# Column groups of the TensorE array for three products of the delta rule and for the heads' turn

## The chip, the cores and the metric

The kernel runs on one core of one Trainium2 chip, as one program in one launch. The metric is the device time of that program in microseconds. The core has five engines that run their own instruction streams and meet at semaphores: TensorE (PE), VectorE (DVE), ScalarE (ACT), GpSimd (POOL) and SyncE (SP), which issues the DMAs.

## The reference

The reference is a network of two layers over x of shape (B=2, T=2048, D=128). Each of its four parts is added to x and normalised.

1. A memory attention: a decayed linear recurrence in chunks of 64 tokens.
2. An attention of 8 heads of 64, whose value and output projections mix 5 experts by gates. For each head: scores, softmax, product with the values, and the mix by the output gates.
3. A mixer of 4 heads of 32: three short convolutions make q, k, v; a delta rule runs over chunks of 32 tokens; a convolution of several scales, a gate and an output projection follow.
4. A routed layer of 8 experts.

The two that the change touches, cut to what matters:

```python
scores = jnp.einsum('bhid,bhjd->bhij', q * scale, k)
probs = jax.nn.softmax(scores, axis=-1)
attn = jnp.einsum('bhij,bhjd->bihd', probs, v)
...
u = attn @ vc          # attn: the solved triangular system of a chunk (32 x 32)
w = attn @ kbc
def step(S, x):
    qi, ki, ui, wi = x
    a_loc = jnp.einsum('bhcd,bhed->bhce', qi, ki) * incl_lower
    ui = ui - wi @ S
    oi = qi @ S + a_loc @ ui
    S = S + jnp.einsum('bhcd,bhcv->bhdv', ki, ui)
    return (S, oi)
```

## The kernel before, in words

The stages run one after the other: `memory_attention`, `attention_inputs`, `attention_heads`, `attention_output`, the mixer's (`turned_inputs`, `mixer_projections`, `delta_rule`, `multi_scale`, `mixer_output`), and the routed layer. Tokens are cut into tiles of 128 (NI = 16 for each of the two sequences of the batch). In each stage each engine has an instruction order written out by hand, and semaphore counts tie them together.

**attention_heads** goes over 16 pairs of sequence and head in a loop. A head has four blocks of 512 queries (QB, NQB), each with 8 steps of two key tiles. In a step PE makes the products for the row maxima of queries to come (L613), scores (L630, L631) and values (L642, added up in `ps_o`, transposed: two halves of 64 rows by 512 queries); ACT takes the exponential (L730); DVE reduces the maxima (L781) and adds part of the probabilities (L786 to L796), POOL adds the others (L888). At the end of a block DVE joins the two sums (L801), adds their halves (L806: `sums`), and ACT copies the product into `o_t`. Then comes PE's **turn** (L646 to L653), 12 steps after the block's start: for each of the four query tiles i one product with `o_t`'s 128 columns as weights and `fold2` as the moving 64 columns (L651; it also folds the two halves into one), and one with `sums`' 128 columns as weights and a column of ones (L652). DVE takes the reciprocal (L811) and normalises into `o_n` (L814); POOL multiplies `o_n` by the output gates of five experts (L902) and adds this to `zo` (L909; for the first head of a sequence it writes `zo` at once, except in its last block).

**delta_rule** first makes all chunks' triangular systems, which DVE solves for the first group of four tiles and POOL for the other three (`solve`); the solved blocks go through DRAM and come back as block-diagonal matrices `bd` by DMA (`load_bd`, waits on `solved` and on `uw_done`). Then PE goes over 16 tiles, each of four chunks of 32 tokens, both sequences b and four heads h side by side:

```python
for i in range(NI):
    chunk(i, 0)
    if i + 1 < NI:
        prepare(i + 1)
    chunk(i, 1)
    chunk(i, 2)
    if i + 1 < NI:
        values(i + 1)
    chunk(i, 3)
    outputs(i)
```

`prepare` turns k, k beta and v beta (L1611) and couples q with k (L1594); `values` makes u (L1627) and w (L1631) of a tile from `bd`; `chunk` makes w S (L1641), q S (o, L1646, added up in `ps_o`) and, when DVE has made `ui` (L1744), k ui (s, L1649, added up in `ps_s` over all chunks). DVE multiplies `ps_s` by the block-diagonal mask `heads` into `state` (L1747), which the next chunk needs. So the state is 128 x 128 with four blocks of 32 x 32 on its diagonal and zeros elsewhere. `outputs` adds the local part (L1658), and DVE's `expand` (L1735) spreads the couplings over `at` after its part of chunk 1. L1594, L1631, L1641 and L1658 have weights of 32 columns at a `tile_position` (0, 32 g), which puts them into one of four column groups of the array. The products are fp32, which PE takes as two records of weight load and matmul each; those of the heads at L613, L630 and L631 are one record.

Of the kernel before, what the change touches and what calls it, by code (L numbers as in the profile page):

```python
# [18 lines left out]
P = 128  # L19
# [8 lines left out]
H, DH, E, SEL = 8, 64, 5, 2  # L28
# [411 lines left out]
def attention_heads(nc, space, kept, lay, zo_dram, w_q, w_k):  # L440
# [15 lines left out]
    QT = QB // P  # L456
# [25 lines left out]
    sum_d, sum_p, sums = sb("sum_d", [P, 2, QB]), sb("sum_p", [P, 2, QB]), sb("sums", [P, QB])  # L482
    o_t = sb("o_t", [P, QB])
# [4 lines left out]
    fold2 = sb("fold2", [P, DH])  # L488
    zo = kept.big[:, 0:NI * E * DH].rearrange("p (i e k) -> p i e k", i=NI, e=E)

    ps_s, ps_mp = ps("ps_s", [P, 2, 2, QB]), ps("ps_mp", [P, 2, QB])
# [50 lines left out]
    with space.block() as whole:  # L542
# [33 lines left out]
        def _(pe):  # L576
# [69 lines left out]
            def turn(head, qb):  # L646

                pe.wait_ge(o_copied, BEGUN + NQB * head.n + qb + 1)
                pe.wait_ge(d_added, BEGUN + DADDS * (NQB * head.n + qb + 1))
                for i in range(QT):  # L650
                    pe.matmul(turned_o[:, i, 0:DH], o_t[:, i * P:(i + 1) * P], fold2[:], start=True, stop=True)  # L651
                    last = pe.matmul(turned_o[:, i, DH:DH + 1], sums[:, i * P:(i + 1) * P], kept.ones[:, 0:1], start=True, stop=True)  # L652
                last.then_inc(o_turned, 1)  # L653

            def body(before, this, after):
# [754 lines left out]
def delta_rule(nc, space, kept, lay, nt_dram, xt_dram):  # L1410
# [56 lines left out]
    def chunk_of(i, c):  # L1467
        return slice(i * P + c * CH, i * P + (c + 1) * CH)

    def group_of(c):  # L1470
        return slice(c * CH, (c + 1) * CH)
# [18 lines left out]
    with space.block() as block:  # L1490
# [99 lines left out]
        def _(pe):  # L1590
# [29 lines left out]
            def values(i):  # L1620
                s = i % 2
                pe.wait_ge(bd_loaded[i % 2], BEGUN + 16 * NC * (i // 2 + 1))
                pe.wait_ge(t_copied, BEGUN + B * (i + 1))
                for b in range(B):
                    for h in range(MH):
                        cols = group_of(h)
                        pe.matmul(ps_t[b][:, U_AT, cols], bd[s][:, b * MH + h, :], b_tok[:, b, 1, cols], start=True, stop=True)  # L1627
                for b in range(B):
                    for h in range(MH):
                        cols = group_of(h)  # L1630
                        last = pe.matmul(ps_t[b][cols, W_AT, :], b_tok[:, b, 0, cols], bd[s][:, b * MH + h, :], start=True, stop=True,  # L1631
                                         tile_position=(0, h * MD))
                last.then_inc(uw_done, 1)

            def chunk(i, c):
                s, rows, n = i % 2, group_of(c), NC * i + c
                if c == 0:
                    pe.wait_ge(uw_copied, BEGUN + i + 1)
                for b in range(B):
                    pe.wait_ge(state_made, BEGUN + B * (n - 1) + b + 1) if n else pe.wait_ge(made, BEGUN + MASKS)  # L1640
                    pe.matmul(ps_w[b][rows, 0, :], w[s][:, b, rows], state[:, b, :], start=True, stop=True,  # L1641
                              tile_position=(0, c * CH)).then_inc(ws_done, 1)
                if c == 0:
                    pe.wait_ge(o_kept, BEGUN + i)
                for b in range(B):
                    pe.matmul(ps_o[:, 0, b, rows], state[:, b, :], q[:, b, chunk_of(i, c)], start=c == 0 and b == 0, stop=False)  # L1646
                for b in range(B):
                    pe.wait_ge(ui_made, BEGUN + B * n + b + 1)
                    pe.matmul(ps_s[b][:, 0, :], k_tok[s][rows, b, :], ui[s][rows, b, :], start=n == 0, stop=True, skip_group_check=True,  # L1649
                              tile_position=(c * CH, 0)).then_inc(s_done, 1)  # L1650

            def outputs(i):
                s = i % 2
# [770 lines left out]
```

## Time and profile before

| what | value |
|---|---|
| median of 3 runs | 3166.97 us (3162.84 to 3171.18) |
| profiled execution | 3172.62 us |
| its span | 3170.9 us |
| its mean granted TensorE clock | 0.849 |
| PE busy in the span | 2538.9 us (80%) |
| DVE, POOL, ACT busy | 2051.6, 1465.3, 954.7 us |
| instructions | 36532 |

The profile is one execution. A row of a timeline gives the start and the length of instructions in us, the engine, the line, the tiles out<-in, weights and moving shape, and xcount for so many alike in a run; in brackets, where there is any, the idle time ahead of it and what ended it. Ends of matmuls are modelled, so the distance between starts says more than a length. A granted clock of 1.00 is 2.4 GHz, 0.50 is 1.2 GHz.

### The profile page before, as it was taken

How to read it: one execution, taken by the hardware profiler on the slowest of the kernel's cores; microseconds unless marked ns; L12 is line 12 of the kernel's file. 1: busy time of each engine (PE TensorE's matmuls, PEld its weight loads, DVE VectorE, ACT ScalarE, POOL GpSimd, SP SyncE). 2: the span in 40 equal slices, each digit the busy share in tenths (PEclk: the TensorE clock that was granted, in tenths of full speed). 3: DMA queues.
4: the chain of work that ended last, by engine and by line, in shares of the span. 5: the costliest groups of instructions: out<-in, count | busy, mean ns of one | idle time of the engine just before them, and what ended most of it. 6: DMA issues, size and time to landing. Idle time of an engine off the chain costs nothing. (4 is left out here: it accounts for less than half of the span.)

```text
span 3170.9 us, 36532 instructions
## 1 busy us (share of the span) xinstructions
PE 2538.9 (80%) x10939; PEld 1398.2 (44%) x10939; DVE 2051.6 (65%) x2698; ACT 954.7 (30%) x1501; POOL 1465.3 (46%) x858
## 2 busy tenths in 40 slices
PE   6439999999999999999999966855999797854172
PEld 5214444444444444444444444323888643323072
DVE  3478887888879987878878823463222374875234
ACT  3214444344434443344334312221111001421052
POOL 1035778777777777777777531013800000000403
PEclk9859999999999999999999967986555598875596
DMA  1100000000000000000000021004100000000412
GB/s 55 29 7 1 1 1 2 1 1 1 1 1 17 17 1 1 1 1 1 2 1 0 9 83 40 0 0 90 28 20 21 5 0 8 0 0 0 123 47 70
DMA packets 105863, 54.40 MB, mean 17 GB/s; under 512 B 49457, under 2 KB 100335, under 8 KB 105711
## 3 DMA queue, kind: packets, MB, share of 16 engines
q1 hardware_dynamic: 103663, 48.26, 5.7%
q0 software_dynamic: 2048, 4.20, 0.4%
q8 instruction: 86, 1.41, 0.2%
q14 instruction: 66, 0.54, 0.1%
HBM read 27.12 MB, written 20.97 MB: 15 GB/s over the span
## 5 line engine op out<-in xcount | busy, mean ns | idle before, releaser
L781 DVE TENSOR_REDUCE attention_heads_m_parts<-attention_heads_ps_mp 128x2 f32<-128x1024 f32 x512 | 624.4, 1219 | 253.9 <-PE attention_heads_ps_mp L613 251.0
L730 ACT ACTIVATE attention_heads_probs<-attention_heads_ps_s 128x1024 f32<-128x1024 f32 x512 | 524.4, 1025 | 820.6 <-PE attention_heads_ps_s L631 815.0
L642 PE MATMUL attention_heads_ps_o<-attention_heads_probs,attention_heads_v 128*64 128x512 f32 x2048 | 509.0, 619 | 0.0
L630 PE MATMUL attention_heads_ps_s<-attention_heads_qhh,attention_heads_khl 128*128 128x512 f32 x1024 | 463.6, 453 | 0.5 <-ACT attention_heads_probs L730 0.5
L631 PE MATMUL attention_heads_ps_s<-attention_heads_qlm,attention_heads_kh 128*128 128x512 f32 x1024 | 411.2, 402 | 0.0
L888 POOL TENSOR_TENSOR attention_heads_sum_p<-attention_heads_sum_p,attention_heads_probs 128x1024 f32<-128x1024 f32 x128 | 355.7, 2779 | 13.0 <-ACT attention_heads_probs L730 1.0
L613 PE MATMUL attention_heads_ps_mp<-attention_heads_khl,attention_heads_qhh 64*128 64x512 f32 x512 | 259.9, 508 | 80.7 <-DVE attention_heads_m_parts L781 78.9
L902 POOL TENSOR_TENSOR attention_heads_pool_tmp<-attention_heads_o_n,keep_o 128x1280 f32<-128x1280 f32 x58 | 137.7, 2374 | 333.8 <-DVE attention_heads_o_n L814 333.8
L796 DVE TENSOR_TENSOR attention_heads_sum_d<-attention_heads_sum_d,attention_heads_probs 128x1024 f32<-128x1024 f32 x128 | 287.1, 2243 | 1.6
L613 PEld LDWEIGHTS attention_heads_ps_mp<-attention_heads_khl,attention_heads_qhh 64*128 64x128 f32 x512 | 95.5, 187 | 419.8 <-DVE attention_heads_m_parts L781 297.1
L630 PEld LDWEIGHTS attention_heads_ps_s<-attention_heads_qhh,attention_heads_khl 128*128 128x128 f32 x1024 | 194.1, 190 | 152.9 <-issue 101.0
L613 PE MATMUL attention_heads_ps_mp<-attention_heads_kh,attention_heads_qhh 64*128 64x512 f32 x512 | 259.7, 507 | 0.0
L642 PEld LDWEIGHTS attention_heads_ps_o<-attention_heads_probs,attention_heads_v 128*64 128x64 f32 x2048 | 127.0, 139 | 249.9 <-issue 248.4
L631 PEld LDWEIGHTS attention_heads_ps_s<-attention_heads_qlm,attention_heads_kh 128*128 128x128 f32 x1024 | 196.5, 192 | 24.1
L909 POOL TENSOR_TENSOR big<-big,attention_heads_pool_tmp 128x1280 f32<-128x1280 f32 x58 | 194.2, 3348 | 4.6
L888 POOL TENSOR_TENSOR attention_heads_sum_p<-attention_heads_probs 128x1024 f32<-128x1024 f32 x64 | 180.1, 2815 | 27.3 <-ACT attention_heads_probs L730 27.3
L875 POOL TENSOR_TENSOR attention_heads_v<-attention_heads_v,attention_heads_pool_tmp 128x1024 f32<-128x1024 f32 x64 | 187.9, 2936 | 5.0
L801 DVE TENSOR_TENSOR attention_heads_sum_d<-attention_heads_sum_d,attention_heads_sum_p 128x1024 f32<-128x1024 f32 x64 | 151.1, 2361 | 41.8 <-POOL attention_heads_sum_p L888 40.9
L873 POOL TENSOR_TENSOR attention_heads_pool_tmp<-xv,gate_v 128x1024 f32<-128x1024 f32 x64 | 138.6, 2166 | 2.7 <-POOL attention_heads_v L873 2.2
L1167 POOL COPY big<-turned_inputs_x_n 128x256 f32 x32 | 13.4, 420 | 271.9 <-DVE turned_inputs_x_n L1121 271.9
L1744 DVE TENSOR_TENSOR delta_rule_ui<-delta_rule_ps_w,delta_rule_u 32x128 f32<-32x128 f32 x128 | 35.2, 286 | 145.2 <-PE delta_rule_ps_w L1641 138.4
L651 PE MATMUL attention_heads_ps_x<-attention_heads_fold,attention_heads_o_t 128*128 128x64 f32 x512 | 112.0, 303 | 14.4 <-DVE attention_heads_sums L806 8.2
(350 smaller groups left out, 3996.3 us busy)
## 6 DMA issues: line engine op xcount, KB each, us to landing
zo_dram<-big SPq DMA_DIRECT2D x8, 640.0 KB, 3.2
attention_output_zo_in<-zo_dram SPq DMA_DIRECT2D x16, 320.0 KB, 2.9
attention_heads_qlm<-attention_heads_m_rows SPq DMA_DIRECT2D x256, 0.5 KB
xs_dram<-route_tokens_zeros SPq DMA_DIRECT2D x1, 2560.0 KB
experts_x_in<-xs_dram SPq DMA_DIRECT2D x40, 64.0 KB, 1.8
ys_dram<-experts_y SPq DMA_DIRECT2D x40, 64.0 KB, 1.6
memory_attention_x_in<-L_attn_out_dram SPq DMA_DIRECT2D x16, 128.0 KB, 2.1
x_dram<-attention_inputs_x_n SPq DMA_DIRECT2D x16, 128.0 KB, 1.8
```

The source lines that it names most:

```text
L613: last = pe.matmul(ps_mp[:, c, :], qhh[rows, q * P:(q + 1) * P], high[rows, block(2 * half + c)], start=True, stop=True)
L630: pe.matmul(ps_s[:, t % 2, a, :], khl[head.s][:, keys], qhh[:, block(qb)], start=True, stop=False)
L631: last = pe.matmul(ps_s[:, t % 2, a, :], kh1[head.s][:, keys], qlm[:, block(qb)], start=False, stop=True)
L642: last = pe.matmul(ps_o[a * DH:(a + 1) * DH, :], v[head.s][:, 2 * j + a, :], probs[:, j, a, :], start=j == 0, stop=j == STEPS - 1)
L730: act.activation(probs[:, j], ps_s[:, t % 2], ACT.Exp).then_inc(exp_done, 1)
L781: dve.tensor_reduce(m_parts[:, q, 2 * half:2 * half + 2], ps_mp[:], AX.X, ALU.max).then_inc(mp_free, 1)
L796: dve.tensor_tensor(sum_d[:], probs[:, 0] if k == 0 else sum_d[:], probs[:, k + 1], ALU.add).then_inc(d_added, 1)
L801: dve.tensor_tensor(sum_d[:], sum_d[:], sum_p[:], ALU.add).then_inc(d_added, 1)
L873: ins = pool.tensor_tensor(v[head.s][:] if k == 0 else part, xv, gate, ALU.mult)
L875: ins = pool.tensor_tensor(v[head.s][:], v[head.s][:], part, ALU.add)
L888: pool.tensor_tensor(sum_p[:], probs[:, P_SLOT] if k == 0 else sum_p[:], probs[:, P_SLOT + 1 + k], ALU.add).then_inc(p_added, 1)
L909: pool.tensor_tensor(zo[:, tiles], zo[:, tiles], part, ALU.add).then_inc(z_added, 1)
```

## The change

In three places one product with 128 columns of weights becomes four products with 32 columns of weights each, in the four column groups of the array. (1) `turn`: L651 and L652 each become four; all products of `o_t` now come ahead of all those of `sums`. (2) `values`: u's product for each b and h becomes four, one for each chunk c. (3) `chunk`: o's product for each b becomes four, one for each head; s's product, except in the very first chunk, becomes four of 32 x 32, in which only the diagonal blocks are made; the first chunk writes the whole of `ps_s` as before. Semaphores, waits and the other engines' instructions stay as they are.

```diff
                 for i in range(QT):
-                    pe.matmul(turned_o[:, i, 0:DH], o_t[:, i * P:(i + 1) * P], fold2[:], start=True, stop=True)
-                    last = pe.matmul(turned_o[:, i, DH:DH + 1], sums[:, i * P:(i + 1) * P], kept.ones[:, 0:1], start=True, stop=True)
+                    for g in range(P // 32):
+                        rows, queries = slice(g * 32, (g + 1) * 32), slice(i * P + g * 32, i * P + (g + 1) * 32)
+                        pe.matmul(turned_o[rows, i, 0:DH], o_t[:, queries], fold2[:], start=True, stop=True, tile_position=(0, g * 32))
+                for i in range(QT):
+                    for g in range(P // 32):
+                        rows, queries = slice(g * 32, (g + 1) * 32), slice(i * P + g * 32, i * P + (g + 1) * 32)
+                        last = pe.matmul(turned_o[rows, i, DH:DH + 1], sums[:, queries], kept.ones[:, 0:1], start=True, stop=True,
+                                         tile_position=(0, g * 32))
                 last.then_inc(o_turned, 1)
...
                         cols = group_of(h)
-                        pe.matmul(ps_t[b][:, U_AT, cols], bd[s][:, b * MH + h, :], b_tok[:, b, 1, cols], start=True, stop=True)
+                        for c in range(NC):
+                            pe.matmul(ps_t[b][group_of(c), U_AT, cols], bd[s][:, b * MH + h, group_of(c)], b_tok[:, b, 1, cols],
+                                      start=True, stop=True, tile_position=(0, c * CH))
...
                 for b in range(B):
-                    pe.matmul(ps_o[:, 0, b, rows], state[:, b, :], q[:, b, chunk_of(i, c)], start=c == 0 and b == 0, stop=False)
+                    for h in range(MH):
+                        pe.matmul(ps_o[group_of(h), 0, b, rows], state[:, b, group_of(h)], q[:, b, chunk_of(i, c)],
+                                  start=c == 0 and b == 0, stop=False, tile_position=(0, h * MD))
                 for b in range(B):
                     pe.wait_ge(ui_made, BEGUN + B * n + b + 1)
-                    pe.matmul(ps_s[b][:, 0, :], k_tok[s][rows, b, :], ui[s][rows, b, :], start=n == 0, stop=True, skip_group_check=True,
-                              tile_position=(c * CH, 0)).then_inc(s_done, 1)
+                    if n == 0:
+                        last = pe.matmul(ps_s[b][:, 0, :], k_tok[s][rows, b, :], ui[s][rows, b, :], start=True, stop=True,
+                                         tile_position=(c * CH, 0))
+                    else:
+                        for h in range(MH):
+                            cols = group_of(h)
+                            last = pe.matmul(ps_s[b][cols, 0, cols], k_tok[s][rows, b, cols], ui[s][rows, b, cols], start=False,
+                                             stop=True, skip_group_check=True, tile_position=(c * CH, h * MD))
+                    last.then_inc(s_done, 1)
```

## Rows read from the trace of the kernel before

**Rows 1.** The page: granted clock in 40 slices (section 2); one group (section 5).

```profile
PEclk9859999999999999999999967986555598875596
...
L1744 DVE TENSOR_TENSOR delta_rule_ui<-delta_rule_ps_w,delta_rule_u 32x128 f32<-32x128 f32 x128 | 35.2, 286 | 145.2 <-PE delta_rule_ps_w L1641 138.4
```

**Rows 2.** Stretches: length, busy per engine (instructions), granted clock, DMA share, GB/s.

```profile
250.00:1900.00 1650.00, 1542.79 (x6368) 755.42 (x6367) 1313.81 (x1201) 650.09 (x781) 1207.83 (x447) 0.96 0.02 7
...
2220.00:2300.00 80.00, 80.00 (x471) 64.59 (x470) 22.96 (x72) 9.09 (x36) 69.12 (x137) 0.50 0.12 27
```

**Rows 3.** PE in order, one tile of the delta rule: start us, us, line, xcount.

```profile
2240.60 1.08 PE L1631 MATMUL delta_rule_ps_t<-delta_rule_bd,delta_rule_b_tok 128*32 128x128 f32 x16
...
2248.60 1.54 PE L1611 MATMUL delta_rule_ps_t<-ident,qk_nkb_vb 128*128 128x128 f32 x6
...
2250.93 1.06 PE L1641 MATMUL delta_rule_ps_w<-delta_rule_state,delta_rule_w 128*32 128x128 f32 x4
...
2251.92 1.06 PE L1646 MATMUL delta_rule_ps_o<-qk_nkb_vb,delta_rule_state 128*128 128x32 f32 x4
...
2252.92 1.22 PE L1649 MATMUL delta_rule_ps_s<-delta_rule_ui,delta_rule_k_tok 32*128 32x128 f32 x4
...
2254.09 1.06 PE L1641 MATMUL delta_rule_ps_w<-delta_rule_state,delta_rule_w 128*32 128x128 f32 x4
...
2257.22 3.62 PE L1627 MATMUL delta_rule_ps_t<-delta_rule_b_tok,delta_rule_bd 128*128 128x32 f32 x16
...
2260.78 1.08 PE L1631 MATMUL delta_rule_ps_t<-delta_rule_bd,delta_rule_b_tok 128*32 128x128 f32 x16
...
2261.65 1.06 PE L1641 MATMUL delta_rule_ps_w<-delta_rule_state,delta_rule_w 128*32 128x128 f32 x4
```

**Rows 4.** PE in order, delta rule at granted clock 1.00.

```profile
2193.01 0.65 PE L1594 MATMUL delta_rule_ps_a<-ms,qk_nkb_vb 128*32 128x128 f32 x16
...
2193.58 10.57 PE L1665 MATMUL delta_rule_ps_w<-delta,ident 128*128 128x512 f32 x24
...
2204.00 1.97 PE L1627 MATMUL delta_rule_ps_t<-delta_rule_b_tok,delta_rule_bd 128*128 128x32 f32 x16
...
2205.90 0.64 PE L1631 MATMUL delta_rule_ps_t<-delta_rule_bd,delta_rule_b_tok 128*32 128x128 f32 x16
```

**Rows 5.** Weight loads, grouped by line and shape: xcount, busy us, mean ns.

```profile
L1631 PEld LDWEIGHTS delta_rule_ps_t<-delta_rule_bd,delta_rule_b_tok 128*32 128x32 f32 x256 | 9.3, 156 | 1.5
```

**Rows 6.** DVE in order, same tile of the delta rule.

```profile
2253.75 0.72 DVE L1747 TENSOR_TENSOR delta_rule_state<-delta_rule_ps_s,delta_rule_heads 128x128 f32<-128x128 f32 x2 [1.43 <-PE delta_rule_ps_s L1649]
...
2254.38 1.28 DVE L1735 TENSOR_TENSOR ms<-delta_rule_ps_a,delta_rule_causal 128x512 f32<-128x512 f32 x2
```

**Rows 7.** PE in order, one turn of the attention heads.

```profile
1023.91 0.41 PE L651 MATMUL attention_heads_ps_x<-attention_heads_fold,attention_heads_o_t 128*128 128x64 f32 x2
...
1025.76 0.49 PE L613 MATMUL attention_heads_ps_mp<-attention_heads_khl,attention_heads_qhh 64*128 64x512 f32 x1
```

**Rows 8.** DVE in order, one block of queries of the heads.

```profile
508.55 2.94 DVE L801 TENSOR_TENSOR attention_heads_sum_d<-attention_heads_sum_d,attention_heads_sum_p 128x1024 f32<-128x1024 f32 x1 [0.37 <-POOL attention_heads_sum_p L888]
...
512.54 1.70 DVE L806 TENSOR_TENSOR attention_heads_sums<-attention_heads_sum_d 128x512 f32<-128x512 f32 x1
...
518.34 0.42 DVE L814 TENSOR_TENSOR attention_heads_o_n<-attention_heads_ps_x,attention_heads_r_sum 128x256 f32<-128x256 f32 x1
```

**Rows 9.** POOL in order, the same block: [idle before <-releaser].

```profile
519.09 2.34 POOL L902 TENSOR_TENSOR attention_heads_pool_tmp<-attention_heads_o_n,keep_o 128x1280 f32<-128x1280 f32 x1 [5.39 <-DVE attention_heads_o_n L814]
```

**Rows 10.** Stretches: two heads, columns as in Rows 2.

```profile
768.20:873.80 105.60, 99.18 (x400) 48.72 (x400) 86.30 (x77) 40.73 (x50) 78.37 (x29) 0.95 0.00 1
...
873.80:974.40 100.60, 95.19 (x401) 45.66 (x401) 82.99 (x77) 41.54 (x51) 78.98 (x29) 1.00 0.00 1
```

**Rows 11.** PE in order, around a turn at granted clock 0.50.

```profile
791.58 0.50 PE L613 MATMUL attention_heads_ps_mp<-attention_heads_khl,attention_heads_qhh 64*128 64x512 f32 x1 [1.69 <-DVE attention_heads_m_parts L781]
...
793.70 0.53 PE L651 MATMUL attention_heads_ps_x<-attention_heads_fold,attention_heads_o_t 128*128 128x64 f32 x2
...
797.04 0.79 PE L613 MATMUL attention_heads_ps_mp<-attention_heads_khl,attention_heads_qhh 64*128 64x512 f32 x1
```

## The prediction

> **What bounds the kernel now.** I read the page first, then stretches by stage, then each stage's engines in order of time.
>
> The slices show two regions [rows 1]. In slices 2 to 23 TensorE is granted full clock nearly throughout; from there on it drops to 0.5 to 0.8. Between 250 and 1900 us the attention heads run: PE is busy 1542.79 of 1650 us at 0.96, with DVE at 1313.81 and POOL at 1207.83 close behind it [rows 2]. The delta rule between about 2200 and 2500 us is different: PE is busy 80.00 of 80.00 us, at a granted clock of 0.50, which is the 1.2 GHz level [rows 2]. There nothing but PE's own work sets the time, so each microsecond taken out of PE counts until another engine comes up. DVE's 22.96 us in the same 80 leave much room; POOL's 69.12 are the solving of later systems, which are awaited only much later.
>
> One tile of 128 tokens is 2240.60 to 2260.78, 20.18 us [rows 3]. In it u (L1627) takes 3.56 us (2257.22 to 2260.78, 16 matmul records: an fp32 product is two), w (L1631) 0.87, the turns L1611 and couplings L1594 2.33 (2248.60 to 2250.93), and each of four chunks 3.16 (2250.93 to 2254.09): L1641 0.99, o (L1646) 1.00, s (L1649) 1.17.
>
> The rows give the price of a record. u's records have 128 columns of weights and 32 moving columns, and come every 222 ns; w's have 32 columns of weights and 128 moving, and four of them, in four column groups, come every 0.87/4 = 218 ns, 54 ns each [rows 3]. At clock 1.00 the same 16 records take 1.90 us (119 ns each) and L1594's 16 take 0.57 (36 ns each) [rows 4]. So a record costs its longer side, weights or moving, and column groups run beside each other. That weights also load beside each other is seen in L1631's loads: 256 of them, 156 ns each, make 39.9 us, but the engine is busy 9.3 [rows 5].
>
> **u, o and s.** All three become column groups in which both sides are 32 columns, with four times the records. No row has such a shape. Lower bound: a quarter of 222 ns for four records together, 14 ns a record. Upper bound: the fastest pace of column groups that rows show, 54 ns at half clock [rows 3] and 36 at full [rows 4], which those shapes owe to 128 moving columns. I take 16 ns at half clock, near the lower bound, because moving and weights both shrink to a quarter and the loads overlap [rows 5].
>
> u: 64 records x 16 = 1.0 us, 2.55 less per tile. o: 16 x 16 = 0.26 instead of 1.00. s: 0.26, and 0.45 with the change to 32-row tiles and its last result, instead of 1.17. The price of changing the array's shape I read from L1641: four records need 4 x 218 = 0.87 but take 0.99 [rows 3], so about 0.13; o no longer changes it (w, ws and o then have one shape), s still does.
>
> The Trainium skill (TensorEngine Tiling (Array Packing), Key Properties) says that a change of tiling mode drains TensorE; the 0.13 us agree. By it one drain of two in a chunk goes, about what is counted.
>
> A chunk's PE work would be 0.99 + 0.26 + 0.45 = about 1.7 us. But now the way through DVE can be longer: ws of the first batch 0.63 after its start, ui 0.286 [rows 1], hand-offs of 0.04, s 0.5, state 0.29 (of the pair's 0.72 [rows 6]): about 1.9. Where other PE work lies between (turns, values, outputs), PE's 1.7 stands; between chunks 1 and 2 it is 1.9. And DVE's two expansions L1735, 1.28 us, go ahead of the next chunk's ui in DVE's queue [rows 6]: until now hidden behind PE, they now hold chunk 2 by some 0.6. The tile is then: chunk 0 1.7, prepare 2.4, chunk 1 1.9, chunk 2 2.3, values 2.0, chunk 3 1.7, outputs 1.0 = 13.0, which is 7.2 less. Fourteen inner tiles give 101, the first (u partly at full clock) 3.5, the last (no prepare, no values after it) 4.5: **-109 us**. Bounds: at 54 ns a record u saves 0.1 a tile and a chunk 0.27: -17. With DVE's part wholly hidden the tile is PE's own 11 us: -138. What else could be late: the blocks of the solved systems come by DMA, share 0.12 [rows 2], and I find room for them a tile ahead; that costs nothing unless a tile falls below some 9 us.
>
> **The turn of outputs and sums.** Now eight products, 16 records, take 1023.91 to 1025.76, 1.85 us at full clock [rows 7] and 793.70 to 797.04, 3.34 at half [rows 11]. The change gives 64 records; at 8 ns (half of 16) 0.5 us, plus an entry switch of about 0.1 and the drain of the last: 0.65 to 0.95. PE saves 1.0 a turn at full clock. Upper bound: 36 ns a record [rows 4], 2.3 us, a loss of 0.45 and the switch.
>
> Is PE what sets the time here? In one block of queries DVE ends L814 at 518.76, POOL begins L902 at 519.09 after waiting 5.39 us for it [rows 8, 9], and DVE's join L801 waited 0.37 for POOL [rows 8]. The period is a circle of DVE and POOL. The turn sits between L806, which ends at 514.24, and L814 at 518.34, but DVE has queued work there and no wait stands ahead of L814 [rows 8]. So most of the 64 turns bring nothing; PE only waits longer. Where PE does set the pace: the first head of each batch, where POOL writes the mix without adding it (8 turns, 7 us), the tail after the last head (3 turns, 3 us), and blocks that catch up after a fall of the clock.
>
> Such falls can be seen: a head lasts 100.60 us with clock 1.00 and 105.60 with 0.95 [rows 10]; about five of sixteen heads are like the second, some 24 us in all. In the slow one PE had just waited 1.69 us on DVE, and the turn after that ran at half clock [rows 11]. A shorter turn gives back 2 us in each turn at half clock, some 8 us over the five; a longer wait on DVE may make falls more frequent. I take these together as -2, and **-12 us** for the heads, from -40 (no falls left) to +30 (many more).
>
> **Sum.** 3172.62 (span 3170.9 and 1.7 around it) - 109 - 12 = 3051.6. The profiled execution is 5.65 above the median 3166.97, so the median comes to about **3046**, 3.8% less. What this kernel's measurement can tell from no change is about 0.3%, 9.5 us.
>
> **Rivals.**
> 1. The heads' clock falls more often. PE waits there already, the turn's saving is added to the wait, and one fall follows such a wait [rows 11]. If nine more heads are like the slow one, 9 x 5 = 45: 3091. Against it: the head without a fall has PE idle for 5.4 of its 100.60 us as well [rows 10]. Chance 0.11.
> 2. The delta rule's clock rises. With less PE work per tile nothing in the rows tells whether 0.50 stays; it was 1.00 up to 2205.90 [rows 4] and 0.50 after that, with PE without a pause. At full clock DVE's chain sets the tile: 4 x (0.57 + 0.57) + 1.28 = 5.8 and the PE steps between, about 9.5: 14 x 3.5 = 49 more, 2997. Chance 0.05.
> 3. A floor per record in cycles. If a record of the array costs what the column groups show however few columns move, it is 54 ns at half clock [rows 3] and 27 at full: u 3.46, o 0.86, s 1.0, together 0.1 a tile and 0.27 a chunk less, 17 in all, and the turn's 1.73 and its switch gain nothing: about 3150. For it: L652 with one moving column costs no less than L651 with 64, both being part of the 1.85 us [rows 7]; but there 128 columns of weights explain it. Chance 0.11. The Trainium skill (same page, Instruction Overhead) warns that a product has some 60 cycles of overhead on this chip, and that a tiling factor should not be taken from a dimension that is small already. By that as an estimate, 50 ns at half clock for a record if none overlap, the sum would be about 3135; no row here has a record short enough to show it.
> 4. Slower: quadrupled records cost what the shown column groups cost, because PE takes them no faster. At 54 ns at both clocks the delta rule still gains 17, but the turn becomes 3.5 us, 1.7 longer, on the 24 turns or so where PE is last: +41, 3191. It decides from about 50 ns a record: there the delta rule's -32 and the heads' +35 cancel. Against it: more than four of w's loads of 156 ns run at once on average [rows 5], so one is issued in under 40 ns. Chance 0.06.
> 5. The column groups do not overlap for short records, and u, o, s and turn stay what they were: 3167. Chance 0.04.
>
> **How the numbers follow.** The forecast has 0.63, with its own range of 3005 to 3085 (u, o and s at 14 to 25 ns, DVE's share of the tile 0 to 3 us, heads -40 to +30). Rivals 1 and 2 lie within 2990 to 3115, which leaves out rivals 3 to 5, 0.21: that is the range. Faster by over 0.3%: forecast and rivals 1 to 3, 0.90; within it: rival 5 and a little of 4, 0.04; slower 0.06.
>
> **What would show it.** Right: L1627, L1646 and nearly all L1649 with four times the records, at 14 to 20 ns each at clock 0.50; tiles 12 to 14 us apart; DVE's ui, or L1735 before it, named as PE's releaser in chunks 1 and 2; L651 to the next L613 0.65 to 0.95 us; head windows at full clock still 100.6. Wrong: records at 30 ns or more, a tile above 15 us, a clock above 0.6 in the delta rule, or more than eight heads at 105 us. The forecast leans most on the record's price and on the clock staying at its level in the delta rule.

## The result and the profile after

The changed kernel takes 2973.76 us (2971.47 to 2978.39, 4 runs) against 3169.07 before on the same chip: ratio 0.938, 95% interval 0.9347 to 0.9413, or 195 us less. That is outside the predicted range, 16 us below its lower end. Ratios leave out executions over 1.5% longer than the fastest of their kernel, while the medians in this document are over all of them, so the two can differ by some us.

Two executions were profiled, 3170.9 and 2969.8 us of span. Cut at the first and last matmul of each stage in the traces, they compare so:

| stage | before, us | after, us | difference |
|---|---|---|---|
| attention heads | 1664.3 | 1634.8 | -29.5 |
| attention output, from the heads' end | 78.0 | 70.6 | -7.4 |
| from there to the first u of the delta rule | 265.3 | 265.0 | -0.3 |
| delta rule, first u to last output | 314.4 | 157.5 | -156.9 |
| everything else | 848.9 | 841.9 | -7.0 |

The stretches of the heads and of the delta rule, first before and then after (columns as in [rows 2]):

```profile
196.10:1860.40 1664.30, 1560.98 (x6398) 756.18 (x6398) 1341.39 (x1217) 663.33 (x798) 1227.25 (x456) 0.96 0.01 4
2203.70:2518.10 314.40, 311.37 (x1860) 251.50 (x1862) 90.17 (x286) 34.88 (x139) 85.83 (x167) 0.52 0.09 21
```

```profile
194.90:1829.80 1634.90, 1498.76 (x9457) 685.25 (x9461) 1339.60 (x1217) 662.95 (x798) 1228.10 (x456) 0.97 0.01 4
2165.40:2323.00 157.60, 133.34 (x4151) 109.28 (x4154) 83.26 (x286) 33.29 (x139) 85.85 (x167) 0.87 0.20 44
```

The third figure from the right is the one to see: the clock granted in the delta rule went from 0.52 to 0.87, while PE's busy time fell from 311 to 133 us. PE is no longer busy throughout; it idles for 24 of 157.6 us. In the heads the clock is nearly the same.

PE through one tile of the changed delta rule, in order:

```profile
2237.64 0.47 PE L1665 MATMUL delta_rule_ps_s<-delta_rule_ui,delta_rule_k_tok 32*32 32x32 f32 x16 [0.99 <-DVE delta_rule_ui L1761]
...
2238.03 0.73 PE L1634 MATMUL delta_rule_ps_t<-delta_rule_b_tok,delta_rule_bd 128*32 128x32 f32 x62
...
2238.62 0.95 PE L1639 MATMUL delta_rule_ps_t<-delta_rule_bd,delta_rule_b_tok 128*32 128x128 f32 x14
...
2239.36 0.42 PE L1649 MATMUL delta_rule_ps_w<-delta_rule_state,delta_rule_w 128*32 128x128 f32 x1
...
2241.93 0.73 PE L1649 MATMUL delta_rule_ps_w<-delta_rule_state,delta_rule_w 128*32 128x128 f32 x4
...
2247.66 0.47 PE L1665 MATMUL delta_rule_ps_s<-delta_rule_ui,delta_rule_k_tok 32*32 32x32 f32 x16 [0.98 <-DVE delta_rule_ui L1761]
2248.06 0.73 PE L1634 MATMUL delta_rule_ps_t<-delta_rule_b_tok,delta_rule_bd 128*32 128x32 f32 x62
...
2256.79 0.73 PE L1634 MATMUL delta_rule_ps_t<-delta_rule_b_tok,delta_rule_bd 128*32 128x32 f32 x62
```

u is L1634 now, w L1639, w S L1649, o L1655, s L1665. The tile is 2238.03 to 2248.06, 10.03 us, against 20.18 in [rows 3]. u's 64 records have started by 2238.62, in 0.59 us or 9 ns each at full clock, where 16 records took 1.90 at full clock [rows 4] and 3.56 at half [rows 3]. The clock's own mark is in the same rows: chunk 3's L1649 at 2239.36 has records of 0.42 us, at half clock, and full clock is back before the next tile's u. The next tile, 2248.06 to 2256.79, runs at full clock throughout and takes 8.73 us.

DVE in the same tile:

```profile
2245.58 0.51 DVE L1764 TENSOR_TENSOR delta_rule_state<-delta_rule_ps_s,delta_rule_heads 128x128 f32<-128x128 f32 x2 [0.17 <-PE delta_rule_ps_s L1665]
2246.01 1.28 DVE L1752 TENSOR_TENSOR ms<-delta_rule_ps_a,delta_rule_causal 128x512 f32<-128x512 f32 x2
2247.32 0.49 DVE L1761 TENSOR_TENSOR delta_rule_ui<-delta_rule_ps_w,delta_rule_u 32x128 f32<-32x128 f32 x2
```

L1752 is the expansion, two operations and 1.28 us as in [rows 6]. It sits between the state of chunk 1 and ui of chunk 2, and PE waits 0.98 us for that ui (2247.66 above).

### The profile page after: what moved, and what is told of

Read it like the earlier page. It is cut to its first block and busy times, and to the rows that moved or that the text cites. A ratio compares the mean times of both kernels' runs of the same rounds, so it can differ in the third digit from the quotient of the medians.

```text
span 2969.8 us, 47260 instructions
## 1 busy us (share of the span) xinstructions
PE 2286.4 (77%) x16303; PEld 1177.1 (40%) x16303; DVE 2043.2 (69%) x2698; ACT 952.9 (32%) x1501; POOL 1465.8 (49%) x858
## 5 line engine op out<-in xcount | busy, mean ns | idle before, releaser
L613 PE MATMUL attention_heads_ps_mp<-attention_heads_khl,attention_heads_qhh 64*128 64x512 f32 x512 | 260.6, 509 | 105.0 <-DVE attention_heads_m_parts L787 102.7
L802 DVE TENSOR_TENSOR attention_heads_sum_d<-attention_heads_sum_d,attention_heads_probs 128x1024 f32<-128x1024 f32 x128 | 273.7, 2138 | 1.6
L613 PEld LDWEIGHTS attention_heads_ps_mp<-attention_heads_khl,attention_heads_qhh 64*128 64x128 f32 x512 | 95.8, 187 | 444.5 <-DVE attention_heads_m_parts L787 344.8
L613 PE MATMUL attention_heads_ps_mp<-attention_heads_kh,attention_heads_qhh 64*128 64x512 f32 x512 | 260.5, 509 | 0.0
L807 DVE TENSOR_TENSOR attention_heads_sum_d<-attention_heads_sum_d,attention_heads_sum_p 128x1024 f32<-128x1024 f32 x64 | 162.8, 2543 | 73.1 <-POOL attention_heads_sum_p L894 72.5
L915 POOL TENSOR_TENSOR big<-big,attention_heads_pool_tmp 128x1280 f32<-128x1280 f32 x58 | 207.7, 3580 | 4.6
L894 POOL TENSOR_TENSOR attention_heads_sum_p<-attention_heads_probs 128x1024 f32<-128x1024 f32 x64 | 167.9, 2624 | 27.6 <-ACT attention_heads_probs L736 27.6
L1361 PE MATMUL multi_scale_ps_y<-v_ch,multi_scale_taps 128*128 x240 | 106.1, 600 | 11.9 <-DVE multi_scale_taps L1392 9.0
L1409 DVE SCALAR_TENSOR_TENSOR multi_scale_far<-v_ch,multi_scale_w,multi_scale_far 128x512 f32<-128x512 f32 x120 | 90.2, 752 | 17.1
```

The source lines that it names most:

```text
L613: last = pe.matmul(ps_mp[:, c, :], qhh[rows, q * P:(q + 1) * P], high[rows, block(2 * half + c)], start=True, stop=True)
L802: dve.tensor_tensor(sum_d[:], probs[:, 0] if k == 0 else sum_d[:], probs[:, k + 1], ALU.add).then_inc(d_added, 1)
L807: dve.tensor_tensor(sum_d[:], sum_d[:], sum_p[:], ALU.add).then_inc(d_added, 1)
L894: pool.tensor_tensor(sum_p[:], probs[:, P_SLOT] if k == 0 else sum_p[:], probs[:, P_SLOT + 1 + k], ALU.add).then_inc(p_added, 1)
L915: pool.tensor_tensor(zo[:, tiles], zo[:, tiles], part, ALU.add).then_inc(z_added, 1)
```

## The experiments

Ratios are to the kernel before, run in between on the same chip. Stage lengths are from the traces, as in the table above.

**The turn alone (e1).**

```diff
 turn: as in the change
 values, chunk: as before
```

> Only the heads' turn in column groups; the delta rule as before. In the trace of the changed kernel the heads are some 29 us shorter and the stage after them some 7. Theory A (the turn sets PE's time in many blocks, whatever happens later): 25 to 35 us less than before, ratio about 0.99, and the delta rule unchanged at clock 0.50 and about 315 us from its first u to its last output. Rival (a circle of DVE and POOL sets the heads' period, as the prediction had it): 12 us less or nothing.

Ratio 0.9965 (0.9918 to 1.0012): 11 us less, from 26 less to 4 more; the medians lie 25 apart. In the trace its heads take 1632.5 us, and the delta rule is nearly as it was:

```profile
2167.80:2476.90 309.10, 305.36 (x1860) 246.62 (x1862) 89.98 (x286) 34.74 (x139) 84.71 (x166) 0.54 0.09 22
```

The whole time can't tell 11 from 30 us here; part of its scatter lies ahead of any changed line, as the heads begin anywhere between 195 and 220 us of the span in the fourteen profiled executions. The stage can tell: over the profiled executions whose turn is old (before and e2, e3, e4, e6, e9 below) the heads take 1646.6 to 1664.3 us, mean 1653.7; over the seven whose turn is new, 1629.3 to 1634.8, mean 1632.4. (e5's turn is old too; its profiled execution is one of the longest of that kernel and is left out. Its heads take 1664.4 us and would raise the mean by 1.5.) So the turn is worth about 21 us, between the two theories, and the 29.5 of the first pair hold some of the scatter.

**u, o and s, without the turn (e2).**

```diff
 turn: as before
 values, chunk: as in the change
```

> u, o and s in column groups; the heads' turn as before. Theory A (the parts lie in stages of their own and add): the whole change's 195 less the turn's 25 to 35, so 160 to 170 us less than before, ratio about 0.948, with the delta rule's main part at about 158 us and a clock of 0.8 to 1.0. Rival (the shorter turn changes the clock or the time of what follows): less than 150.

Ratio 0.9476 (0.9386 to 0.9567), 171 us less by the medians 3169.97 and 2998.67, 166 by the ratio. The delta rule:

```profile
2191.90:2348.00 156.10, 131.96 (x4147) 107.97 (x4150) 82.88 (x285) 33.29 (x139) 85.67 (x167) 0.88 0.20 45
```

156 us, as in the whole change. The parts lie in different stages and add.

**u alone (e3), and o with s alone (e4).**

```diff
 e3: only the lines of values
 e4: only the lines of chunk
```

> Only u in column groups. Theory A (the clock rises only when most of a tile's records are packed): the clock in the delta rule stays near 0.50, a tile loses u's 2.5 us at half clock, 16 tiles 41 us, ratio about 0.987. Rival (each part adds its share and raises the clock by itself): clock above 0.6 in the delta rule and 60 us or more less.

> Only o and s in column groups. Theory A (the clock rises only when most of a tile's records are packed): u's 16 records with 128 columns of weights still make up 3.6 us of the tile at half clock, the clock stays at 0.50 for most of the stretch, a chunk loses 1.2 to 1.5 us, 64 chunks 75 to 95 us, ratio about 0.973; together with u alone well short of the 158 us that all three bring. Rival (work adds, clock is a bystander): 115 us or more less, so that u and o with s add to the joint gain.

u alone: 0.9667 (0.9569 to 0.9765), 115 us less by the medians, 106 by the ratio. o with s: 0.9682 (0.9577 to 0.9788), 112 us less by the medians, 101 by the ratio. The delta rule in the one and in the other:

```profile
2196.70:2403.10 206.40, 193.32 (x2631) 152.71 (x2634) 85.67 (x286) 33.81 (x139) 85.74 (x167) 0.80 0.15 33
```

```profile
2210.60:2406.40 195.80, 176.02 (x3387) 149.73 (x3389) 85.48 (x286) 33.57 (x139) 85.65 (x167) 0.76 0.15 35
```

Both expectations of the first theory fail, and in the same way: each part alone raises the clock, to 0.80 and 0.76. e4's rival, by which the clock is a bystander and the two parts add up to the joint gain, fails as well. u's records explain only this much at half clock (start us, length, line and count in the kernel with u alone):

```profile
2296.92 1.08 PE L1628 MATMUL delta_rule_ps_t<-delta_rule_b_tok,delta_rule_bd 128*32 128x32 f32 x64
2297.80 1.06 PE L1633 MATMUL delta_rule_ps_t<-delta_rule_bd,delta_rule_b_tok 128*32 128x128 f32 x16
```

0.88 us for 64 records, 13.8 ns each, where it was 3.56: 2.7 us a tile, 43 us in 16 tiles. The delta rule is 108 us shorter. The other 65 come with the higher clock. The two parts alone (108 and 119 us) add to more than the 157 of both, as they would if the second can't raise a clock that the first has raised already. In the whole change PE also waits for DVE, 18 us in all, which is a second reason; these runs don't separate the two.

**u four times over (e5).**

```diff
+                        for again in range(4):
+                            for c in range(NC):
+                                pe.matmul(ps_t[b][group_of(c), U_AT, cols], ...)
```

> The kernel before with u in column groups, and each of u's products made four times over, so that u takes 256 records a tile. At the half clock's pace of one quarter of a 128-column record this is as much array time as u's 16 records took before. Clock theory (the granted clock rises because the column groups fill the array, not because work is gone): the half-clock time in the delta rule falls much as with u alone (299 to some 80 to 120 us), u costs about 2.2 us a tile at full clock, and the kernel is some 75 to 95 us faster than before. Work theory (time comes from records that are gone): no faster than before, within 10 us.

Ratio 0.9933 (0.9883 to 0.9984). In the profiled execution, the second longest of ten (3172.99 us, median 3158.18), the delta rule takes 301.3 us at a mean clock of 0.69, between the two theories. The expectation had a wrong price in it:

```profile
2218.40:2519.70 301.30, 259.67 (x5703) 209.87 (x5706) 87.14 (x286) 34.36 (x139) 85.81 (x167) 0.69 0.11 24
```

```profile
2315.79 3.21 PE L1629 MATMUL delta_rule_ps_t<-delta_rule_b_tok,delta_rule_bd 128*32 128x32 f32 x232
2320.21 0.40 PE L1629 MATMUL delta_rule_ps_t<-delta_rule_b_tok,delta_rule_bd 128*32 128x32 f32 x24 [1.21 <-issue]
2320.42 0.62 PE L1634 MATMUL delta_rule_ps_t<-delta_rule_bd,delta_rule_b_tok 128*32 128x128 f32 x16
```

The 256 records take 4.63 us (2315.79 to 2320.42), and 1.21 us of it PE waited for nothing but its own issue; in other tiles such a gap is up to 3.12 us. So this kernel spends more time in u than the one before, idles there, and the test does not decide.

**Six more products in each chunk of the kernel before (e6).** They use the whole array and write where nobody reads.

```diff
+            def fill(n):
+                for j in range(n):
+                    pe.matmul(ps_o[:, 1], kept.ident[:], spread(heads[:], 1, 2), start=False, stop=False, ...)
...
+                fill(6)
                 for b in range(B):
                     pe.wait_ge(ui_made, BEGUN + B * n + b + 1)
```

> The kernel before with six additional products in each chunk, between o and s: 128 x 128 weights, 256 moving columns, added into columns that nobody reads. PE is busy without pause before, so this adds 6 x 0.43 = 2.6 us a chunk at half clock and 1.3 at full. Clock theory (full use of the array raises the clock): the clock in the delta rule rises above 0.8, a tile goes from 20.2 to about 15.5 us, and the kernel is 50 to 75 us faster although PE does more. Work theory, or a theory by which it is the pauses of the changed kernel that raise the clock: clock stays at 0.50, 64 x 2.6 = 165 us slower.

Ratio 1.0115 (1.0067 to 1.0162), 27 us slower by the medians, 36 by the ratio. The delta rule, and then PE in one chunk:

```profile
2190.10:2544.30 354.20, 349.11 (x2629) 283.53 (x2631) 82.89 (x286) 33.30 (x139) 86.13 (x167) 1.00 0.08 19
```

```profile
2300.28 2.84 PE L1637 MATMUL delta_rule_ps_o<-delta_rule_heads,ident 128*128 128x256 f32 x12
2303.05 0.71 PE L1654 MATMUL delta_rule_ps_s<-delta_rule_ui,delta_rule_k_tok 32*128 32x128 f32 x4
```

The clock is 1.00 over the whole stretch, with PE as busy as before (349 of 354 us). I had mis-sized the products: twelve records take 2.77 us at full clock, not 1.3, so 64 chunks hold 177 us of them. At half clock they would be twice that; the stretch would be over 600 us. It is 354, and without the products' length 177.

**Two products instead of six (e9).**

```diff
-                fill(6)
+                fill(2)
```

> The kernel before with two additional products in each chunk instead of six: four records of 256 columns, about 0.85 to 0.95 us a chunk at full clock. With six, the clock was 1.00 throughout and the delta rule 354 us, of which 64 x 2.77 = 177 were the additional products, so the kernel's own records took about 177 us at full clock against 314 at half. Clock theory: the clock stays near 1.00, the delta rule takes 177 + 64 x 0.95 = 238 us, and the kernel is 60 to 85 us faster than before although PE does more work. Rival (records that are gone make the gain): 64 x 1.7 = 109 us slower at half clock.

Ratio 0.9831 (0.977 to 0.9892): 60 us faster by the medians (3168.98 to 3108.47) and 53 by the ratio, with every product of the kernel before still there and 128 more.

```profile
2204.20:2447.80 243.60, 238.53 (x2115) 186.27 (x2117) 82.81 (x286) 33.28 (x139) 85.67 (x167) 1.00 0.12 28
```

The delta rule is 243.6 us against 314.4, with 238.5 us of PE busy. This is the run that decides: more work on the same engine, less time, and nothing in the profile but the clock to explain it. The clock is at 1.00 when the stretch begins, as in the kernel before, and here it does not fall. From two and six products: (354.2 - 243.6) / 4 = 27.7 us for one product a chunk, so with none 243.6 - 55.3 = 188 us, a little more than by the products' length alone. As an estimate, the kernel before, held at full clock, would need some 188 us in the delta rule instead of 314. It is a low one, since the added products also cover waits for DVE: in the first tile of the kernel before, in part at full clock, PE waited 0.55 us for ui in chunk 2.

**Six products in the changed kernel (e10).**

```diff
 the change, and
+                fill(6)
```

> The changed kernel with the same six products in each chunk, to hold the clock at 1.00 and hide DVE's chain: what is left of the difference to the kernel before with six is the worth of the packed records at full clock, with no part of the clock in it. u goes from 1.90 to 0.55 us a tile, o and s of a chunk from some 0.46 and 0.64 to 0.26 each: 16 x 1.35 + 64 x 0.55 = 57 us less than 354, about 297 us for the delta rule, and some 30 to 40 us faster than before in all with the heads' part. If it is the clock that makes nearly all, this difference is far below the 157 us of the change.

```profile
2183.00:2476.60 293.60, 285.85 (x4915) 231.65 (x4918) 80.90 (x285) 33.30 (x139) 84.90 (x165) 1.00 0.11 24
```

293.6 us, 60.6 less than with six in the kernel before, both at clock 1.00 (ratio to the kernel before 0.9873, 0.9816 to 0.993). So the packed records are worth some 60 us at full clock, if something else covers DVE's chain. In the change itself only 188 - 157.5 = 31 of it comes out, since there PE waits for DVE and the clock still falls once in most tiles.

**Four products in chunk 2 of the changed kernel (e7).**

```diff
+                if c == 2:
+                    fill(4)
```

> The changed kernel with four such products in chunk 2 alone, where PE waits 0.98 us for DVE's ui, 0.85 us at full clock. Clock theory: the falls of the clock that follow this wait become rarer, the half-clock time in the delta rule goes from 41 us to under 20, and the delta rule is 5 to 15 us shorter. Rival (the falls have another cause): the same half-clock time, and the delta rule the same or up to 10 us longer.

Ratio 0.9496 (0.9429 to 0.9564). The delta rule, and PE in one chunk 2:

```profile
2176.90:2335.30 158.40, 147.48 (x4280) 119.52 (x4282) 81.91 (x286) 33.40 (x139) 84.53 (x165) 0.98 0.19 44
```

```profile
2265.14 1.99 PE L1645 MATMUL delta_rule_ps_o<-delta_rule_heads,ident 128*128 128x256 f32 x8
2267.07 0.33 PE L1671 MATMUL delta_rule_ps_s<-delta_rule_ui,delta_rule_k_tok 32*32 32x32 f32 x16
```

Clock 0.98 instead of 0.87; but the products take 1.93 us, a wait of 0.99 held only half of them, and the stretch stays at 158.4 us. The price cancels the gain. This run alone can't say that the falls follow the wait, because the same products keep the clock up in e6 and e9 as well. The trace of the change says it: of the eleven falls in its delta rule ten come within 1.2 us behind a wait of 0.98 us for ui in chunk 2, and the other behind a wait of 2.62 us for the loads of q.

**DVE's expansion behind chunk 2 (e8).**

```diff
-                    if c == 1 and i + 1 < NI:
+                    if c == 2 and i + 1 < NI:
                         expand(i + 1)
```

> The changed kernel with DVE's expansion for the next tile put after its part of chunk 2 instead of chunk 1, so that PE's products of u and w lie beside it. Theory (DVE's expansion ahead of chunk 2's ui is on the path): chunk 2 loses its wait of 0.98 us, falls of the clock become rarer, the delta rule is 10 to 20 us shorter. Rival (the expansion now delays chunk 3's ui by as much): no change.

Ratio 0.9428 (0.937 to 0.9487), 2966.95 us, which does not tell it from the change; the delta rule is 146.9 us, 10.6 less than in the change, at clock 0.94, now with nothing added to PE. Tiles of 8 us appear, and with them a new wait. The stretch, and PE in order:

```profile
2163.80:2310.80 147.00, 124.39 (x4148) 100.58 (x4150) 82.66 (x285) 33.29 (x139) 85.45 (x166) 0.94 0.21 47
```

```profile
2256.56 0.73 PE L1634 MATMUL delta_rule_ps_t<-delta_rule_b_tok,delta_rule_bd 128*32 128x32 f32 x62
...
2264.75 1.01 PE L1634 MATMUL delta_rule_ps_t<-delta_rule_b_tok,delta_rule_bd 128*32 128x32 f32 x64
...
2272.97 1.08 PE L1600 MATMUL delta_rule_ps_a<-ms,qk_nkb_vb 128*32 128x128 f32 x16 [3.21 <-DMA ms<-qk_nkb_vb]
```

The couplings at 2272.97 wait 3.21 us for the loads of q; three such waits take 11.6 us. Those loads stand in SP's queue behind the store of the solved blocks, which waits for POOL.

**The loads of q first (e12), beside the change itself (e11).**

```diff
             for i in range(2, NI):
+                load_apart_q(i)
                 if i == 4:
                     load_sys(3)
                 if i % G == 0:
                     store_xt(i // G)
                 load_bd(i)
-                load_apart_q(i)
...
-                    if c == 1 and i + 1 < NI:
+                    if c == 2 and i + 1 < NI:
                         expand(i + 1)
```

> The changed kernel once more, beside the next one on one chip: 0.938 of before, delta rule 157 us.

> The changed kernel with DVE's expansion behind its part of chunk 2 (delta rule 147 us, of which 11.6 us are waits of PE for the loads of q, queued on SP behind the store of solved blocks), and the loads of q put ahead of that store in SP's queue. Theory (the order of SP's queue makes the wait): the waits for q go to under 3 us and the delta rule to 135 to 142 us, the kernel 15 to 22 us below the changed one. Rival (the solved blocks themselves come too late): the wait moves from q to the blocks, delta rule 147 us, 8 to 12 us below the changed one.

The change again: 2991.01 us (2982.45 to 2997.84), ratio 0.9431 (0.9389 to 0.9472), delta rule 154.8 us: 178 us below before on this chip, where the first measurement had 195. The new order with the late expansion: 2968.33 us (2951.7 to 2980.05), ratio 0.9361 (0.9314 to 0.9407), every run below every run of the change beside it. Its delta rule, and the larger part of what PE still waits for loads in it:

```profile
2177.10:2315.80 138.70, 121.47 (x4147) 98.31 (x4145) 82.45 (x285) 33.28 (x139) 85.21 (x166) 0.98 0.22 50
```

```profile
2213.26 0.73 PE L1634 MATMUL delta_rule_ps_t<-delta_rule_b_tok,delta_rule_bd 128*32 128x32 f32 x62 [2.65 <-DMA delta_rule_bd<-xt_dram]
```

138.7 us at clock 0.98. The wait has moved in part to the solved blocks `bd`, 4.9 us in two places, of which this is one, so both theories hold a share. The clock falls twice in this stretch, each time behind one of these two waits. By its ratio and its delta rule this is the best kernel of the study.

## Why the prediction was wrong

**The step that failed** is "the clock staying at its level in the delta rule". The prediction summed the tile at half clock, 13.0 us, and put a full clock into rival 2 with a chance of 0.05. The mean clock went from 0.52 to 0.87, past the 0.6 that the prediction named as a sign of being wrong. Of the 72 us between 3046 and 2974, 48 lie in the delta rule (157 us less for 109); the rest is spread over the heads and over stages whose code is the same.

Rival 2's delta rule, 109 + 49 = 158 us less, is close to the 156.9 of the trace, but in part by luck: its tile at full clock was 9.5 us where the trace has 8.73, and it had no falls, which bring most tiles to about 10.0. That rival and the range left no room below 2990, because the heads' 12 us stood as a point in it.

One reading behind that step was wrong too. The prediction has PE "without a pause" where the clock falls. The trace of the kernel before has a wait just ahead of the fall, which comes at 2208.8:

```profile
2207.45 0.62 PE L1641 MATMUL delta_rule_ps_w<-delta_rule_state,delta_rule_w 128*32 128x128 f32 x4 [0.91 <-ACT delta_rule_w L1708]
```

The same wait, 0.90 us, stands in e9, where the clock does not fall; so it is not the wait alone.

What the runs put in the step's place: before, PE was busy 80.00 of 80.00 us at 0.50 [rows 2], and the prediction kept this level because "nothing in the rows tells whether 0.50 stays". But two more full products in each chunk hold it at 1.00, with PE about as busy (238.5 of 243.6 us). What the engine did while the clock stayed down was, for 12.2 of the 20.18 us of a tile, u, o and s: a record of u moves 32 columns in 222 ns, where one of L1611 moves 128 in 245 (2248.60 to 2250.07), and s uses 32 of the array's 128 rows. w, w S and the couplings, in column groups already, ran between them. Where the clock stays up, in e6 and e9, every chunk has products with 256 moving columns on the whole array among the same u, o and s; in the change, where the clock comes back after each fall, u, o and s are in four column groups at once. Which property of these products the clock follows is not separated by these runs; that it is not the profile's busy share is.

The Trainium skill (TensorE: Matmul & The Clock Gate, Part 1) says that the slow level is the default and activity releases it, by how busy PE has been. The direction agrees with e6 and e9. The word busy does not, if it is read as the profile's busy share: that was 100% at 0.50 [rows 2], and the measurement decides.

Of the 157 us, by the estimate of e9, about 126 are the clock on the kernel's old records (314 to 188) and 31 what is left of the packed records. Taken in the other order the parts would differ: at full clock e10 puts the packed records at some 60.

**The price of a record: right.** 9 ns at full clock for 8 predicted, 13.8 at half for 16. Rivals 3, 4 and 5 fall by this. The Trainium skill (TensorEngine Tiling (Array Packing), Key Properties) has tiles load weights and multiply independently of each other, which agrees: 64 records in 0.59 us.

**The expansion in DVE's queue: right in place, low in size.** It holds chunk 2 by 0.99 us, predicted 0.6. The solved blocks' DMA "costs nothing unless a tile falls below some 9 us": in the change PE does not wait for them, at 8 us tiles 4.9 us (e12). The loads of q, which the prediction did not have, cost 2.6 us in one place in the change, and 11.6 at 8 us tiles (e8).

**The turn: right on PE, right for most heads, low in size.** The changed turn, and one where PE then waits for DVE:

```profile
1088.68 0.66 PE L653 MATMUL attention_heads_ps_x<-attention_heads_fold,attention_heads_o_t 128*32 128x64 f32 x32
1089.15 0.45 PE L657 MATMUL attention_heads_ps_x<-ones,attention_heads_sums 128*32 128x1 f32 x32
1089.54 0.50 PE L613 MATMUL attention_heads_ps_mp<-attention_heads_khl,attention_heads_qhh 64*128 64x512 f32 x1
```

```profile
839.61 0.65 PE L653 MATMUL attention_heads_ps_x<-attention_heads_fold,attention_heads_o_t 128*32 128x64 f32 x32 [0.38 <-DVE attention_heads_khl L776]
840.07 0.45 PE L657 MATMUL attention_heads_ps_x<-ones,attention_heads_sums 128*32 128x1 f32 x32
840.79 0.50 PE L613 MATMUL attention_heads_ps_mp<-attention_heads_khl,attention_heads_qhh 64*128 64x512 f32 x1 [0.26 <-DVE attention_heads_m_parts L787]
```

0.86 us from L653 to L613 for 1.85 [rows 7], inside 0.65 to 0.95. In the second, 1.18, of which 0.26 is the wait for DVE that I expected. The heads gain about 21 us, not 12. Three stretches, first a head of the kernel before in which POOL writes the mix without adding it; then of the changed kernel an ordinary head and that same head:

```profile
1053.20:1151.70 98.50, 94.58 (x402) 45.87 (x404) 87.64 (x77) 41.47 (x50) 68.89 (x27) 1.00 0.02 7
```

```profile
439.70:540.50 100.80, 91.56 (x594) 41.58 (x592) 85.31 (x78) 41.48 (x51) 78.82 (x29) 1.00 0.01 2
1044.40:1139.90 95.50, 90.70 (x594) 41.61 (x592) 79.93 (x77) 41.09 (x51) 69.74 (x27) 1.00 0.02 8
```

An ordinary head at full clock lasts 100.8 us, as it did before (100.60 [rows 10]). So "most of the 64 turns bring nothing" holds: the period there is the circle of DVE and POOL. DVE did wait for PE in it, in the very block of [rows 8], right behind L814, and the shorter turn halves that wait; but DVE's join then waits as much longer for POOL. The rows, before (for the join, 0.37 in [rows 8]) and after:

```profile
520.15 1.23 DVE L781 TENSOR_REDUCE attention_heads_m_parts<-attention_heads_ps_mp 128x2 f32<-128x1024 f32 x1 [1.39 <-PE attention_heads_ps_mp L613]
```

```profile
505.50 2.94 DVE L807 TENSOR_TENSOR attention_heads_sum_d<-attention_heads_sum_d,attention_heads_sum_p 128x1024 f32<-128x1024 f32 x1 [1.13 <-POOL attention_heads_sum_p L894]
...
516.35 1.22 DVE L787 TENSOR_REDUCE attention_heads_m_parts<-attention_heads_ps_mp 128x2 f32<-128x1024 f32 x1 [0.65 <-PE attention_heads_ps_mp L613]
```

The gain lies where the prediction put it, and is larger there. Over the six profiles with the old turn and the seven with the new, the two heads in which POOL only writes gain 5.4 us (predicted 7) and the last two heads 7.5 (predicted 3). The other twelve heads gain 8.4 together, where the prediction had 8 for turns at half clock and took 6 of it back for falls that might become more frequent: heads of 104 us or more occur ten times in the six old profiles and not once in the seven new, where the longest of these twelve takes 103.3. So the 6 us were taken off without need. The stage's mean clock is nearly the same, 0.96 and 0.97, so falls are not rarer but seem to cost less: in the first pair of profiles a head at a mean clock of 0.95 takes 105.5 or 105.6 us before and 103.3 in the change. The page of the changed kernel has this clock line:

```profile
PEclk9859999999999999999999997789589898965596
```

The attention output's 7.4 us and the 7.0 elsewhere are in stages whose code is the same; the former lies between 70.6 and 79.7 us over all these executions, and I give it no cause.

## What to carry to other kernels

A PE that is busy all the time at clock 0.50 need not be at its limit: here full-array products added to it made the stage faster, and that is a cheap test. Count a change to such a stage at both clocks, and give the higher one a real chance. When PE's part then halves, the next waits are already in the profile, as other engines' queue orders. A wait that gets shorter is no gain by itself in a circle of engines: compare whole periods before and after, head by head, to see where a stage really got shorter.

## What the runs showed of the hardware

- Adding 128 products of 256 columns took the delta rule from 314.4 to 243.6 us, with the mean clock at 1.00 instead of 0.52 (e9).
- Records of different column groups run beside each other across instructions. In chunk 1 the first product of o starts together with one of w S, which is in another group (2244.50 both). In chunk 0 it starts only at 2242.66, behind w S, but there it also waits for ACT's copy of the last tile's `ps_o`, which ends at 2242.60; so chunk 0 does not show whether sharing a group makes it wait:

```profile
2242.22 0.38 ACT L1730 ACTIVATE delta<-delta_rule_ps_o 128x256 f32<-128x256 f32 x1 [1.83 <-PE delta_rule_ps_o L1675]
```

```profile
2242.66 0.33 PE L1655 MATMUL delta_rule_ps_o<-qk_nkb_vb,delta_rule_state 128*32 128x32 f32 x16
...
2244.50 0.27 PE L1649 MATMUL delta_rule_ps_w<-delta_rule_state,delta_rule_w 128*32 128x128 f32 x1
2244.50 0.25 PE L1655 MATMUL delta_rule_ps_o<-qk_nkb_vb,delta_rule_state 128*32 128x32 f32 x2
```

- Long runs of short records can leave PE waiting for its own issue: 64 take 0.59 us at full clock (the change) and 0.88 at half (e3), 256 take 4.63, at half and then full clock, with a gap of 1.21 us in them (e5).
